# Squaring the preceding block's keys and values before copying this block's turned rows (graph layer and linear attention, one core)

## Chip, cores and metric

The kernel runs on one core of one Trainium2 chip. The metric is the device time of one execution in microseconds; less is better. Times of several runs are given as a median with the lowest and the highest.

## What is computed

The input is 3125 nodes of 256 float32 features and 50000 edges. The reference is a two-layer graph transformer; each layer adds to the nodes a message-passing term, a linear attention term and then a feed-forward term. The part that matters here is the start of layer 1:

```python
xn = _layernorm(x)                      # second norm, rows of 256
x = x + gat(xn, edge_index, W, att_src, att_dst, bias) + mix(xn)

# gat:  h = xn @ W;  a_src, a_dst = h . att_src, h . att_dst   (4 heads each)
# mix:  qkv = (xn @ w_qkv + b_qkv)  in 8 heads of 32
#       k = _ln(k, kln_g, kln_b);  v = _ln(v, vln_g, vln_b)    # over the 32 of a head
#       kv = einsum('bhnd,bhne->bhde', k, v) / HW
#       out = q @ kv, heads joined;  ret = out + xn
#       gelu(ret @ w1 + b1) @ w2 + b2 + xn
```

So every node row is normed, projected to a table row of 264 numbers for the graph attention (256 features, 8 attention terms) and to 512 numbers, the keys and the values. Each of the 16 groups of 32 keys or values is normed by its own deviation (their means are already taken out of the weights), and the product of keys and values is summed over all nodes.

## The kernel before

The 3125 nodes are 25 blocks of 125 rows (`NB` = 25, `P` = 125). The program is written per engine: each engine has its own instruction queue in an order fixed by hand, and semaphores join them. A wait stands in the queue, and what is behind it in the same queue waits too.

The stages in order: edge lists and counts, three SAGE convolutions, the first attention and feed-forward term, **the loop of second norm and projections**, a short fold of weights (L1031 to L1062), the mixing stage (L1765 to L1772, L1078), the graph attention over gathered edge rows (L627, L1798) and the last experts. The loop touched here takes some 176 us of the span.

In the loop each engine does for block b, in the order of its queue:

- VectorE, `rows_in(b)`: L998 makes the row sum `x1s`; L1000 and L1003 its mean and variance; waits for ScalarE's deviation; L1005 reciprocal; L1009 the normed rows `xls`; L1011 adds them to the residual. Then `normed(b-1)`: L1016 reduces the squares `sq` of the block before to 16 sums; waits for ScalarE's deviation; L1018 reciprocal; L1022 scales keys and values into `kvn`, also after TensorE has used the last `kvn`.
- TensorE: `rows_in(b)` turns `xls` into `psH` (L1705, two transposes); `kv_sum(b-2)` adds keys times values (L1724); `project(b)` waits for both of ScalarE's copies of the turned rows and makes the table row (L1713) into `psO`, and then keys and values (L1718 and, for the bias, L1719) into one of two banks (`kv_of(b)`). The first raises `s_proj` to 2b+1, the second to 2b+2.
- ScalarE, before the change: L1354 deviation of the rows of b; L1356 and L1357 the two copies of the turned rows (`rT` for the projections, `xlT` for the mixing stage); L1361 the Square of the keys and values of b-1, from the bank into `sq`; L1363 their deviation; L1369 and L1370 the table row of b.
- GpSimd: for block b the two elementwise passes over `kvn` (L615 scale, L617 shift), started by L1022.
- SyncE: L523 stores the table row of b, waits for its landing (L525) and gives the buffer `hs` free.

Line numbers here and below are those of the profile.

Of the kernel before, what the change touches and what calls it, by code (L numbers as in the profile page):

```python
# [15 lines left out]
NB = N // P  # L16
# [23 lines left out]
def build(nc, I, out):  # L40
# [12 lines left out]
    with ExitStack() as ctx:  # L53
# [89 lines left out]
        def blk(t, b):  # L143
            return t[:, ds(b, 1), :].rearrange("p a d -> p (a d)")
# [251 lines left out]
        def kv_of(b):  # L396

            return PS[0:P, ds(4 + b % 2, 1), :].rearrange("p a n -> p (a n)")
# [838 lines left out]
        def _(act):  # L1237
# [9 lines left out]
            for i in range(1, 7 * ND, 2):  # L1247
                b, k = divmod(i, 7)
# [100 lines left out]
            xT = lambda b: xlT[:, :, ds(b * P, P)]  # L1349
            two = lambda t: t[:, 0:KC * P].rearrange("p (c n) -> p c n", c=KC)  # L1350
            act.wait_ge(s_biases, 12 * 16)
            def rows_in(b):
                act.wait_ge(s_ln2, b * 6 + 3)
                act.activation(lst[:, 0, 8:9], lst[:, 0, 7:8], ACT.Sqrt, bias=eps[0:P, :]).then_inc(s_ln2_dev, 1)  # L1354
                act.wait_ge(s_ln2_T, b + 2)
                act.activation(rT[:, 0, 0:KC * P], psH[:, 0:KC * P], ACT.Copy).then_inc(s_ln2_T_out, 1)  # L1356
                act.activation(xT(b), two(psH), ACT.Copy).then_inc(s_ln2_T_out, 1)  # L1357

            def normed(b):
                act.wait_ge(s_proj, b * 2 + 2)  # L1360
                act.activation(sq, kv_of(b), ACT.Square).then_inc(s_kv_dev, 1)  # L1361
                act.wait_ge(s_kv_normed, b * 3 + 5)
                act.activation(ss[:, 16:32], ss[:, 0:16], ACT.Sqrt, scale=1.0 / 32, bias=eps[0:P, :]).then_inc(s_kv_dev, 1)  # L1363

            def table_rows(b):

                act.wait_ge(s_proj, b * 2 + 1)
                act.wait_ge(s_out_free, b + 1)
                act.activation(hs, psO[0:P, 0:D + 8], ACT.Copy).then_inc(s_table_row, 1)  # L1369
                act.activation(blk(asd, b), psO[0:P, D:D + 8], ACT.Copy).then_inc(s_att_out, 1)  # L1370

            act.activation(actw[:, :], eps[0:P, :], ACT.Sqrt).then_inc(s_ln2_T_out, 1)
            rows_in(0)
            table_rows(0)
            with act.Fori(1, NB) as b:
                rows_in(b)
                normed(b - 1)
                table_rows(b)
            normed(NB - 1)

            act.wait_ge(s_fold, 14)
# [514 lines left out]
```

## Time and profile before

| | |
|---|---|
| time, median of 3 runs | 2964.01 us (2955.48 to 2966.97) |
| profiled execution, its own time | 2970.97 us |
| its span | 2969.0 us, 44675 instructions |
| TensorE busy | 2321.4 us, 78% of the span |
| VectorE busy | 1553.9 us, 52% |
| ScalarE busy | 385.1 us, 13% |
| GpSimd busy | 1377.3 us, 46% |
| mean granted TensorE clock | 0.864 of 2.4 GHz |

The profile is of one execution, with every instruction's start and duration. PE is TensorE, PEld its weight loads, DVE VectorE, ACT ScalarE, POOL GpSimd and SP SyncE. Starts are microseconds from the start of the span. The granted clock is a mean over a stretch; at any moment it is 1.00 (2.4 GHz) or 0.50 (1.2 GHz).

### The profile page before, as it was taken

The page shows a single profiled execution, that of the slowest core. Times are in us where ns is not written, and L with a number is a line of the kernel's source. Part 1 is how long each engine was busy: PE and PEld are TensorE (multiplying, and loading weights), DVE is VectorE, ACT ScalarE, POOL GpSimd, SP SyncE. Part 2 cuts the span into 40 slices and gives each one's busy share as a digit, 9 for nine tenths or more (in the row PEclk, how much of TensorE's full clock was granted, in tenths as well). Part 3 has the DMA queues.
Part 4 walks back from the last instruction along what each step waited for, and adds up shares of the span by engine and source line. Part 5 has one row for each costly group of instructions (what it writes and reads, how often), then busy time and mean ns, then how long its engine had stood idle before and what let it go on. Part 6 is the DMA issues. An engine that isn't in the chain of part 4 may idle for free. (4 is left out here: it accounts for less than half of the span.)

```text
span 2969.0 us, 44675 instructions
## 1 busy us (share of the span) xinstructions
PE 2321.4 (78%) x8755; PEld 1563.6 (53%) x8756; DVE 1553.9 (52%) x4147; ACT 385.1 (13%) x964; POOL 1377.3 (46%) x1460
## 2 busy tenths in 40 slices
PE   5967788997778977777779987787666776765987
PEld 3635556665556765555555653444444444544444
DVE  6774344552334414555559526612566666665455
ACT  0000011120001111111112223321000000000222
POOL 0001777776777777775440003303777755440000
PEclk9978999998899999999989998877787777666898
DMA  1022333344333344333221010002555433330000
GB/s 50 0 81 88 117 110 111 113 117 130 111 110 114 114 133 133 109 103 89 71 65 22 5 35 19 19 3 65 128 128 130 122 95 90 79 85 5 12 16 16
DMA packets 131314, 233.48 MB, mean 79 GB/s; under 512 B 41234, under 2 KB 85154, under 8 KB 131028
## 3 DMA queue, kind: packets, MB, share of 16 engines
q0 software_dynamic: 63168, 174.18, 21.5%
q1 hardware_dynamic: 51278, 41.44, 4.5%
q10 hardware_dynamic: 16832, 17.46, 1.9%
q8 instruction: 14, 0.23, 0.0%
q14 instruction: 22, 0.18, 0.0%
HBM read 213.63 MB, written 19.36 MB: 78 GB/s over the span
## 5 line engine op out<-in xcount | busy, mean ns | idle before, releaser
L606 POOL DMA_INDIRECT G<-tab,idxc x924 | 883.1, 956 | 326.5 <-issue 262.3
L1551 PE MATMUL PS<-G,oh 128*125 x2232 | 602.0, 420 | 199.2 <-SPq L473 127.3
L1551 PEld LDWEIGHTS PS<-G,oh 128*125 128x125 f32 x2232 | 434.2, 204 | 337.2 <-issue 273.9
L857 DVE TENSOR_SCALAR oh<-iota,boff,dstf 128x125 f32<-128x125 f32 x1116 | 330.4, 362 | 469.3 <-PE PS L1551 393.1
L627 POOL DMA_INDIRECT G<-gtab,idx x392 | 405.9, 1035 | 315.7 <-issue 117.5
L1798 PE MATMUL PS<-bigq,oh 128*125 x976 | 364.1, 536 | 92.1 <-DVE oh L1118 91.6
L1798 PEld LDWEIGHTS PS<-bigq,oh 128*125 128x125 f32 x976 | 243.8, 262 | 154.2 <-issue 102.9
L1487 PE MATMUL PS<-G 128*125 128x512 bf16 (+1 forms) x812 | 172.3, 365 | 46.1 <-DVE G L768 44.7
L615 POOL TENSOR_TENSOR bigv<-bigv 125x512 f32<-125x512 f32 x25 | 35.5, 1421 | 322.3 <-DVE bigv L1022 322.3
L1487 PEld LDWEIGHTS PS<-G 128*125 x812 | 103.9, 140 | 114.7 <-issue 65.7
L1111 DVE TENSOR_TENSOR bigq<-G,bigq x122 | 150.0, 1230 | 25.6 <-issue 25.2
L768 DVE TENSOR_SCALAR G<-G 128x3126 bf16<-128x3126 f16 x116 | 120.0, 1036 | 39.3 <-PE PS L1487 39.2
L575 POOL MEMSET G<- 128x224 f32 x1 | 0.3, 284 | 232.8 <-PE PS L1498 232.8
L1091 DVE TENSOR_SCALAR bigq<-bigq,dcol (+1 forms) x122 | 44.7, 366 | 102.8 <-SPq L539 52.8
L1581 PE MATMUL PS<-bigx,wB 125*125 125x256 f32 x300 | 79.4, 429 | 22.5 <-DMA wB<-adj 12.3
L1786 PE MATMUL PS<-tabh,bigq 125*128 (+1 forms) x488 | 61.9, 188 | 44.6 <-DVE bigq L1091 42.1
L1786 PEld LDWEIGHTS PS<-tabh,bigq 125*128 (+1 forms) x488 | 41.6, 105 | 97.3 <-issue 74.4
L1118 DVE TENSOR_TENSOR oh<-iotab,dstf 128x250 f32 (+1 forms) x244 | 91.7, 412 | 1.1 <-PE PS L1798 0.5
L1618 PE MATMUL PS<-wA,rT 128*125 128x256 f32 x300 | 88.4, 419 | 3.0 <-ACT rT L1290 3.0
L1665 PE MATMUL PS<-bigk,wB 128*128 (+1 forms) x224 | 88.4, 553 | 1.2 <-ACT bigv L1305 0.9
L1673 PE MATMUL PS<-wB,G 128*125 128x256 f32 x400 | 88.2, 381 | 0.0
L1621 PE MATMUL PS<-wA,rT 128*125 128x256 f32 x300 | 85.4, 408 | 0.0
(373 smaller groups left out, 2918.6 us busy)
## 6 DMA issues: line engine op xcount, KB each, us to landing
G<-tab,idxc POOLq DMA_INDIRECT x924, 2.8
bigq<-drow SPq DMA_DIRECT2D x98, 125.0 KB
wB<-adj SPq DMA_DIRECT2D x25, 305.2 KB
G<-gtab,idx POOLq DMA_INDIRECT x392, 3.0
tab<-bigx ACTq DMA_DIRECT2D x50, 125.0 KB
xs<-in_x_dram ACTq DMA_DIRECT2D x25, 125.0 KB
gtab<-bigv SPq DMA_DIRECT2D x25, 125.0 KB
st<-gtab ACTq DMA_DIRECT2D x25, 125.0 KB
```

The source lines that it names most:

```text
L606: pool.indirect_dma_start(out=G[:, t, 0:D], out_offset=None, in_=tab[L][:, :], in_offset=bass.IndirectOffsetOnAxis(ap=idxc[:, t:t + 1], ax ...
L627: pool.indirect_dma_start(out=G[:, t % SLOTS, :], out_offset=None, in_=gtab[:, :], in_offset=bass.IndirectOffsetOnAxis(ap=idx[:, t:t + 1], ...
L768: dve.tensor_scalar(ohS[u % 2], siota, srcf[:, ds(q % NG * U + u, 1)], None, ALU.is_equal).then_inc(s_src_onehot, 1)
L857: dve.tensor_scalar(oh[:, u, :], iota[:, :], boff[:, ds(b, 1)], dstf[:, ds((q + base) % NG * U + u, 1)], ALU.add, ALU.is_equal).then_inc(s ...
L1111: dve.tensor_tensor(w[:, :, 0:D].rearrange("p u (h f) -> p u h f", h=4), G[:, ds(q % AHEAD * U, U), 0:D].rearrange("p u (h f) -> p u h f", ...
L1118: dve.tensor_tensor(oh[:, u:u + 2, :], iotab[:, ds(b % 2, 1), :].broadcast_to((128, 2, P)), dstf[:, ds(q % NG * U + u, 2)].rearrange("p (u ...
L1487: m = pe.matmul(B[k][0:P, 0:n], ohD[:, ds((q + b) % 2 * U + u, 1), :].rearrange("p a n -> p (a n)"), ohS[u % 2][:, 512 * k:512 * k + n], s ...
L1551: m = pe.matmul(sums_of(L, b), oh[:, u, :], G[:, ring(q, u), 0:D + 1].rearrange("p a d -> p (a d)"), start=first and u == 0, stop=False, s ...
L1618: pe.matmul(O, rT[:, 0, c * P:c * P + P], WrT[:, L, c, :], start=(c == 0), stop=False)
L1665: x = pe.matmul(B[m % 4][:, 0:n], w1[:, c, m * 128:m * 128 + 128], xlT[:, c, ds(g * TOK, n)], start=(c == 0), stop=(c == KC - 1))
L1786: m = pe.matmul(PS[:, ds(4 + n % 2, 1), 24 * u:24 * u + 24].rearrange("p a h -> p (a h)"), ohT[:, ds(n % 2, 1), u * ET:u * ET + ET].rearra ...
L1798: pe.matmul(S, oh[:, u, :], wh[:, ds(n % 2 * U + u, 1), :].rearrange("p a d -> p (a d)"), start=False, stop=False, skip_group_check=True). ...
```

## The change

ScalarE's two helpers are cut into four, and the loop calls them in another order. The Square of the keys and values of block b-1 (`squares`), with its wait for `s_proj`, stands behind the deviation of the rows of b and ahead of the two copies of the turned rows of b; the deviation of the keys and values (`normed`) stays behind the copies. The other engines' queues are unchanged, and so are all instructions. Behind the loop the last block's Square and deviation follow each other as before.

```diff
--- before.py
+++ after.py
@@ -1349,16 +1349,20 @@
             xT = lambda b: xlT[:, :, ds(b * P, P)]
             two = lambda t: t[:, 0:KC * P].rearrange("p (c n) -> p c n", c=KC)
             act.wait_ge(s_biases, 12 * 16)
-            def rows_in(b):
+            def row_devs(b):
                 act.wait_ge(s_ln2, b * 6 + 3)
                 act.activation(lst[:, 0, 8:9], lst[:, 0, 7:8], ACT.Sqrt, bias=eps[0:P, :]).then_inc(s_ln2_dev, 1)
+
+            def turned_rows(b):
                 act.wait_ge(s_ln2_T, b + 2)
                 act.activation(rT[:, 0, 0:KC * P], psH[:, 0:KC * P], ACT.Copy).then_inc(s_ln2_T_out, 1)
                 act.activation(xT(b), two(psH), ACT.Copy).then_inc(s_ln2_T_out, 1)
 
-            def normed(b):
+            def squares(b):
                 act.wait_ge(s_proj, b * 2 + 2)
                 act.activation(sq, kv_of(b), ACT.Square).then_inc(s_kv_dev, 1)
+
+            def normed(b):
                 act.wait_ge(s_kv_normed, b * 3 + 5)
                 act.activation(ss[:, 16:32], ss[:, 0:16], ACT.Sqrt, scale=1.0 / 32, bias=eps[0:P, :]).then_inc(s_kv_dev, 1)
 
@@ -1370,12 +1374,16 @@
                 act.activation(blk(asd, b), psO[0:P, D:D + 8], ACT.Copy).then_inc(s_att_out, 1)
 
             act.activation(actw[:, :], eps[0:P, :], ACT.Sqrt).then_inc(s_ln2_T_out, 1)
-            rows_in(0)
+            row_devs(0)
+            turned_rows(0)
             table_rows(0)
             with act.Fori(1, NB) as b:
-                rows_in(b)
+                row_devs(b)
+                squares(b - 1)
+                turned_rows(b)
                 normed(b - 1)
                 table_rows(b)
+            squares(NB - 1)
             normed(NB - 1)
 
             act.wait_ge(s_fold, 14)
```

## Rows read from the trace of the kernel before

**Rows 1.** Head of the page.

```profile
span 2969.0 us, 44675 instructions
```

**Rows 2.** Stretches: width; busy PE, PEld, DVE, ACT, POOL; clock; DMA share; GB/s.

```profile
1778.60:1936.30 157.70, 127.11 (x362) 64.23 (x362) 101.10 (x201) 48.42 (x160) 61.51 (x46) 0.88 0.06 19
...
1957.00:2060.00 103.00, 84.67 (x225) 44.90 (x223) 15.55 (x42) 16.94 (x22) 15.12 (x16) 0.75 0.13 25
...
1778.60:1792.50 13.90, 9.59 (x32) 4.79 (x32) 9.04 (x18) 4.24 (x16) 5.39 (x4) 1.00 0.06 18
```

**Rows 3.** Waits of VectorE, 1755 to 1952: total us, times, longest.

```profile
DVE bigv L1016 <- ACT bigv L1361: 35.9, 25, 4.2
```

**Rows 4.** Order of time, one block: start, duration, engine, line, operation, count.

```profile
1857.50 0.48 DVE L998 SCALAR_TENSOR_TENSOR x1s<-bigq,sel,bigx 125x256 f32 x1
...
1858.76 0.30 ACT L1354 ACTIVATE lst<-lst,eps 125x1 f32<-125x1 f32 x1 [2.02 <-DVE lst L1003]
...
1859.18 1.26 POOL L617 TENSOR_TENSOR bigv<-bigv 125x512 f32<-125x512 f32 x1
1859.28 1.30 DVE L1009 TENSOR_SCALAR xls<-x1s,lst 125x256 f32<-125x256 f32 x1
1860.62 0.42 DVE L1011 TENSOR_TENSOR bigx<-x1s,xls 125x256 f32 x1
...
1860.64 0.43 PE L1705 MATMUL PS<-ident,xls 125*128 125x125 f32 x2 [1.75 <-DVE xls L1009]
...
1860.91 0.61 PE L1724 MATMUL PS<-bigv 125*128 125x128 f32 x4
1861.11 0.38 ACT L1356 ACTIVATE rT<-PS 128x250 f32<-128x250 f32 x1 [2.06 <-PE PS L1705]
1861.38 0.38 ACT L1357 ACTIVATE bigk<-PS 128x250 f32 x1
1861.64 0.60 ACT L1361 ACTIVATE bigv<-PS 125x512 f32 x1
...
1861.89 2.12 PE L1713 MATMUL PS<-wA,rT 128*125 128x264 f32 x4 [0.37 <-ACT bigk L1357]
1862.28 0.69 DVE L1016 TENSOR_REDUCE bigv<-bigv 125x16 f32<-125x512 f32 x1 [1.24 <-ACT bigv L1361]
1863.00 0.31 ACT L1363 ACTIVATE bigv<-bigv,eps 125x16 f32<-125x16 f32 x1 [0.75 <-DVE bigv L1016]
...
1864.42 0.48 DVE L998 SCALAR_TENSOR_TENSOR x1s<-bigq,sel,bigx 125x256 f32 x1
```

**Rows 5.** Order of time, TensorE, projections at the high clock.

```profile
1854.97 1.15 PE L1713 MATMUL PS<-wA,rT 128*125 128x264 f32 x4 [0.37 <-ACT bigk L1357]
...
1857.77 1.12 PE L1719 MATMUL PS<-bigv,ones 1*125 1x512 f32 x2
```

**Rows 6.** Order of time, TensorE, a block that meets the low clock.

```profile
1848.05 2.12 PE L1713 MATMUL PS<-wA,rT 128*125 128x264 f32 x4 [0.37 <-ACT bigk L1357]
...
1852.52 1.12 PE L1719 MATMUL PS<-bigv,ones 1*125 1x512 f32 x2
...
1853.72 0.43 PE L1705 MATMUL PS<-ident,xls 125*128 125x125 f32 x2
```

**Rows 7.** Waits of SyncE's queue, 1755 to 1952.

```profile
SPq L525 <- DMA gtab<-bigv: 58.0, 25, 2.3
```

**Rows 8.** One line each: duration ns min/median/max, first and last start.

```profile
L998 DVE SCALAR_TENSOR_TENSOR x1s<-bigq,sel,bigx x25: 465/476/485, 1760.5 to 1926.7; 125x256 f32 x24, 125x256 f32<-125x256 f32 x1
...
L1009 DVE TENSOR_SCALAR xls<-x1s,lst x25: 411/1302/1307, 1762.3 to 1928.5; 125x256 f32<-125x256 f32 x25
...
L1361 ACT ACTIVATE bigv<-PS x25: 597/605/606, 1771.7 to 1936.3; 125x512 f32 x24, 125x512 f32<-125x512 f32 x1
```

**Rows 9.** Order of time, TensorE, block 0.

```profile
1764.18 2.12 PE L1713 MATMUL PS<-wA,rT 128*125 128x264 f32 x4 [0.74 <-ACT bigk L1357]
...
1769.62 1.12 PE L1719 MATMUL PS<-bigv,ones 1*125 1x512 f32 x2
```

## Prediction

> **What bounds the kernel now.** I read the busy shares and the clock by stage first, then the waits, then the instructions in order of time over one block of the loop. The profiled execution spans 2969.0 us [rows 1] and took 2971.0 us, so 2 us lie around the span; the median of the runs is 2964.0, so its own terms are taken over as they are and the offset of 7 us is kept. The loop of second norm and projections, with 25 blocks, starts at 1760.5 [rows 8] and its last projection ends at 1936.3 [rows 8]. In its steady part TensorE is busy 127.1 of 157.7 us (81%), VectorE 101.1 (64%), ScalarE 48.4 (31%), GpSimd 61.5 (39%), at a mean granted clock of 0.88 [rows 2]. No engine is full. What sets the order is a ring of waits across engines: VectorE's reduction of the squares (L1016) waited for ScalarE's Square (L1361) 25 times, 35.9 us in all [rows 3]. That is the wait which the change is about.
>
> The ring is seen in one block [rows 4]. I count from the start of L998 at 1857.50. VectorE makes the sum and the statistics, ScalarE the deviation (L1354, 1.26 to 1.56), VectorE the normed rows (L1009, 1.78 to 3.08) and their sum (L1011, 3.12 to 3.54). TensorE turns the rows (L1705, 3.14 to 3.57), ScalarE copies them twice (L1356 at 3.61, L1357 at 3.88) and only then squares the block before (L1361, 4.14 to 4.74). VectorE, free since 3.54, starts L1016 at 4.78 after 1.24 us idle. Then L1363, L1018 and L1022 follow each other, and the next L998 starts at 6.92. The period is 6.92 us, and the same number stands between most blocks, from the second on.
>
> The other ring is TensorE's. At the high clock its projections run from L1713 at 1854.97 to the end of L1719 at 1858.89, 3.92 us [rows 5]; the next turn of rows starts at 1860.64, after 1.75 us idle. In the blocks that meet a stretch at the low clock L1713 starts at 1848.05 and L1719 ends at 1853.64, 5.59 us; the next L1705 starts at 1853.72, so TensorE is then as late as VectorE [rows 6]. Roughly every second block is of this kind. TensorE's mean clock of 0.88 is these stretches at 1.2 GHz between stretches at 2.4 GHz; from 1778.6 to 1792.5 it was 1.00 throughout [rows 2].
>
> **The change, part by part.** Nothing is computed that wasn't computed before, and no transfer is added. In the loop the Square of block b-1 is moved ahead of two copies of block b. Its duration, 0.60 us, stays. The instructions that it passes are L1356 and L1357, 0.38 us each. What is new is that ScalarE now meets the wait for the end of L1719 of block b-1 before the wait for L1705 of block b; behind it are queued both copies, for them L1713, and behind those everything of the block.
>
> Where does the Square start now? It needs ScalarE free (after L1354, at 1.56) and L1719 of the block before. At the high clock L1713 starts at 4.39 [rows 4] and L1719 ends 3.92 us later, at 8.31; less the new period of 5.68 (below) that is 2.63. So the Square runs from about 2.67 to 3.27, in a hole that ScalarE had, and the copy at 3.61 isn't touched: the margin is 0.3 us. Cost nothing; without that margin it costs what it lacks.
>
> What is gained: L1016 can start when VectorE is through with L1011, at 3.54 instead of 4.78, a gain of 1.24. The next step must also move up: L1363 is queued behind L1357 on ScalarE. L1016 ends at 4.23, L1357 at 4.26 by its record, but the Square now follows it 0.26 after its start [rows 4], so L1363 can go at 4.14 at the earliest. It goes at about 4.26 instead of 5.50: the bounds are 1.22 to 1.24, and I take 1.24. L1022 needs TensorE to be through with the sum over block b-2 (L1724, 3.41 to 4.02), long before 5.05, where it would start. So the period becomes 6.92 - 1.24 = 5.68 us. TensorE's own ring at the high clock is 3.92 + 1.42 = 5.34, where 1.42 is from L1719's end through the Square (0.04 + 0.60), the two copies (0.27 + 0.38) and the 0.13 to L1713: it fits into 5.68, with 0.34 to spare. ScalarE's store buffer must be free for L1369; the longest wait for the store's landing was 2.3 us [rows 7], far below the period. L1369 waits for L1713, which takes 1.15 [rows 5] from 4.39, and L1369 and L1370 are over before 6.2; the next L1354 is wanted at 5.68 + 1.26 = 6.94.
>
> In the ring there remains the piece from L1022 over GpSimd's two instructions to L1009. L1009 takes 1.30 us as a rule and 0.41 at the least [rows 8], in the first two blocks, where GpSimd is still idle; it ends 0.14 after L617 [rows 4]. All of this keeps its distance from L1022, so 0.9 us of it stays in each period, in the old order and the new.
>
> The ends of the loop: at the start TensorE is late. L1719 of block 0 ends at 1770.74 and its Square began at 1771.7 [rows 8, 9], so the most that it can gain is 0.90; for block 1 TensorE is still the later ring, and the two together give 0.9. Then blocks 2 to 22 give 21 x 1.24 = 26.0. L998 of block 24 comes 26.9 us earlier. Behind it, the last block met a low stretch; at the high clock its L1713 comes at 4.39 and its L1719 ends 3.92 later, 8.31 after L998, where the last Square waited until 1936.3, 9.5 after the last L998 at 1926.7 [rows 8]. That gives up to 1.2 more. Sum: 26.9 + 1.2 = 28.1 us. The fold, the mixing stage and the gathers wait for the loop's end and come earlier by as much; I cost them at nothing, but the mixing stage (1957 to 2060) ran at a mean clock of 0.75 [rows 2], and where its low stretches fall may move by some 4 us either way.
>
> The sum rests on the clock. With the period at 5.68 TensorE's hole before L1705 shrinks from 1.75 to 0.5 us, beside 0.37 before L1713; from 1778.6 to 1792.5, with both holes at full size, the clock held [rows 2], and the block of [rows 6], like that at 1861.89 in [rows 4], began behind a 1.75 us hole. I take it that it then holds at 2.4 GHz for the loop's steady part. The Trainium skill (TensorE: Matmul & The Clock Gate, Part 1: The HAM clock gate) says that the low clock is the default state and that activity releases it; by that rule a denser loop keeps the high clock and the sum is 28, where a rule that left the pattern alone would give 15 (the second case below).
>
> **The rivals.** *A, the forecast: ring shortened, clock holds:* 2964 - 28 = 2936. For it: the 1.24 us idle in 22 blocks, ended by L1361 alone. Against: the margin of 0.3 us for the Square.
>
> *B, the low stretches stay in every second block.* There TensorE's ring is 5.59 + 1.42 = 7.01, in the others 5.34 to 5.68. The pair takes 12.4 to 12.7 instead of 13.84, a gain of 0.57 to 0.72 per block, over 24 blocks 14 to 17 us: 2947 to 2950. For it: that is the pattern of before. Against: the shrunk hole.
>
> *C, slower: the Square stands in front of the copies and the clock stays low.* A block at the low clock, as block 0, takes 6.56 us from L1713 at 1764.18 to L1719's end [rows 9]; with 1.42 the ring is 8.0 against 6.92, over 24 blocks +26 us: 2990. It decides from about half of the blocks: 5.68(1 - p) + 8.0p = 6.92 gives p = 0.53. Against it: TensorE would have to lose its clock while it is busier. The Trainium skill (TensorE: Matmul & The Clock Gate, Part 1, Architectural detail) calls ScalarE's queue strictly first-in first-out; by that the copies can't pass a waiting Square, and at the low clock alone it makes the move cost 0.1 us a block (7.01 against 6.92).
>
> *D, the time doesn't move:* another wait ends at the same moment, above all L1363 behind L1357 or L1369, or what is gained is given back by low stretches in the mixing stage: 2955 to 2970. Against it: L1016's end and L1357's fall together in my count, so at most tenths are lost.
>
> **How the numbers follow.** A has 0.78, B 0.12, D 0.06, C 0.04. The time is A's, 2936. A's own range is 2928 to 2944: bounds of 1.22 to 1.24 per block, the last block's 1.2, 4 us of the mixing stage's clock, and the spread of the runs. The range for 8 in 10 reaches into B: 2927 to 2951. A measurement of this kernel can tell about 0.5%, 15 us, from no change. A is faster by more (28); of B half is (14 to 17); D is same; C slower. Faster 0.85, same 0.11, slower 0.04.
>
> **What would show it.** In the changed kernel's profile L1016's idle time before it, put down to the Square, should fall from 35.9 to under 8 us, the first and the last block's; the L998 starts should be 5.68 apart; VectorE's wait should no longer stand ahead of L1016; TensorE's idle time before L1705 should be 0.5; the granted clock of the loop should be above 0.95; and the last Square should start near 1908. It is wrong if L1356 starts right behind the Square in most blocks (TensorE's ring leads), if L1363 waits for ScalarE rather than for L1016, or if the clock of the loop is at 0.88 or less. The mixing stage should keep its 103 us; if it doesn't, the clock there has moved.

## The result, and the profile after

| | before | changed |
|---|---|---|
| median | 2964.01 us (11 runs, 2955.48 to 2971.20) | 2953.76 us (11 runs, 2946.13 to 2957.06) |
| span of the profiled execution | 2969.0 us | 2944.1 us |
| first to last start of L998 | 166.2 us | 151.9 us |
| mean period of blocks 2 to 24 | 6.92 us | 6.33 us |

The ratio is 0.9963, with an interval of 0.9950 to 0.9977. The kernel became 10 us faster (7 to 15), under the 0.5% that I had set as the bound of a clear gain. I had forecast 28 us, and the median lies above my range of 2927 to 2951. The ratios here and below are to the kernel before as it ran beside each kernel; its medians there were 2960.57 to 2964.20.

The spans differ by 24.9 us, more than the medians. Of this 14.3 us are in the loop. It began 3.4 us earlier, before anything that was changed, and from the last start of L998 to the end it is 1042.3 against 1035.1 us. That last stretch was 1041.3 and 1032.5 us in two further kernels in the old order (below), so it differs by that much between executions, and only the loop is compared here. Its 14.3 us lie inside the interval of the medians.

The head of the changed kernel's page, as [rows 1]:

```profile
span 2944.1 us, 44675 instructions
```

Its stretches, with the columns of [rows 2], the steady part of the loop first and then the mixing stage:

```profile
1774.00:1909.00 135.00, 117.06 (x346) 58.96 (x345) 94.99 (x193) 48.12 (x151) 56.70 (x42) 0.88 0.07 20
...
1940.00:2043.00 103.00, 82.22 (x244) 45.04 (x242) 19.85 (x55) 17.48 (x22) 20.44 (x22) 0.83 0.17 35
```

TensorE is busy 87% of the steady loop where it was 81%, and its mean granted clock is 0.88 as before. The reader should stop at that number: it was to be above 0.95.

The waits that answer to [rows 3], of ScalarE and of VectorE, 1750 to 1952. In the changed kernel L1363 is the Square (L1361 before), L1367 its deviation, L1713 the turn of rows (L1705), L1721, L1726 and L1727 the projections (L1713, L1718, L1719), L1358 and L1359 the copies (L1356, L1357), L1373 the table row (L1369):

```profile
ACT bigv L1363 <- PE PS L1727: 51.9, 25, 3.4
```

```profile
DVE bigv L1016 <- ACT bigv L1363: 24.3, 13, 4.7
```

The Square now waits for the end of the projections in all 25 blocks, and VectorE waits for the Square in 13 blocks instead of 25.

One block at the high clock, in order of time, to be laid beside [rows 4]:

```profile
1833.61 0.48 DVE L998 SCALAR_TENSOR_TENSOR x1s<-bigq,sel,bigx 125x256 f32 x1
...
1835.21 1.12 PE L1727 MATMUL PS<-bigv,ones 1*125 1x512 f32 x2
...
1836.51 0.60 ACT L1363 ACTIVATE bigv<-PS 125x512 f32 x1 [1.34 <-PE PS L1727]
1836.74 0.42 DVE L1011 TENSOR_TENSOR bigx<-x1s,xls 125x256 f32 x1
...
1836.76 0.43 PE L1713 MATMUL PS<-ident,xls 125*128 125x125 f32 x2 [0.43 <-DVE xls L1009]
...
1837.14 0.69 DVE L1016 TENSOR_REDUCE bigv<-bigv 125x16 f32<-125x512 f32 x1
1837.23 0.38 ACT L1358 ACTIVATE rT<-PS 128x250 f32<-128x250 f32 x1
1837.50 0.38 ACT L1359 ACTIVATE bigk<-PS 128x250 f32 x1
1837.86 0.31 ACT L1367 ACTIVATE bigv<-bigv,eps 125x16 f32<-125x16 f32 x1
...
1839.28 0.48 DVE L998 SCALAR_TENSOR_TENSOR x1s<-bigq,sel,bigx 125x256 f32 x1
```

This is the forecast block. The Square starts 2.90 after L998 and is over before the copy; L1016 follows L1011 and has no idle time; the next L998 comes after 5.67 us. TensorE's hole before the turn of rows is 0.43 instead of 1.75.

Two blocks on, with a low stretch:

```profile
1843.67 2.12 PE L1721 MATMUL PS<-wA,rT 128*125 128x264 f32 x4 [0.37 <-ACT bigk L1359]
...
1844.88 0.48 DVE L998 SCALAR_TENSOR_TENSOR x1s<-bigq,sel,bigx 125x256 f32 x1
...
1848.12 1.12 PE L1727 MATMUL PS<-bigv,ones 1*125 1x512 f32 x2
...
1849.16 0.43 PE L1713 MATMUL PS<-ident,xls 125*128 125x125 f32 x2
...
1849.41 0.60 ACT L1363 ACTIVATE bigv<-PS 125x512 f32 x1 [2.74 <-PE PS L1727]
...
1849.91 0.38 ACT L1358 ACTIVATE rT<-PS 128x250 f32<-128x250 f32 x1
1850.04 0.69 DVE L1016 TENSOR_REDUCE bigv<-bigv 125x16 f32<-125x512 f32 x1 [1.61 <-ACT bigv L1363]
...
1852.18 0.48 DVE L998 SCALAR_TENSOR_TENSOR x1s<-bigq,sel,bigx 125x256 f32 x1
```

The projections run from 1843.67 to 1849.24, 5.57 us. ScalarE has waited 2.74 us for them, VectorE 1.61 us for the Square. The copy starts 0.75 us after the start of the turn of rows, where in the block above it started 0.47 after that: it stood behind the Square. From L998 to L998 it is 7.30 us. From block 2 on, 12 of the 22 periods are 5.59 to 5.67 us and 10 are 6.97 to 7.36 us; together 139.2 us against 152.3 before. The first two periods together are 12.7 against 13.9. Of the ten long periods the first is 6.97 us, the five that follow a short one are 7.28 to 7.36, and the four that follow a long one are 7.06 or 7.07.

### The profile page after: what moved, and what is told of

It reads as the page before. It is cut to its first block and busy times, and to the rows that moved or that the text cites. A ratio compares the mean times of both kernels' runs of the same rounds, so it can differ in the third digit from the quotient of the medians.

```text
span 2944.1 us, 44675 instructions
## 1 busy us (share of the span) xinstructions
PE 2306.3 (78%) x8755; PEld 1552.6 (53%) x8756; DVE 1552.2 (53%) x4147; ACT 387.1 (13%) x964; POOL 1377.7 (47%) x1460
## 5 line engine op out<-in xcount | busy, mean ns | idle before, releaser
L1806 PE MATMUL PS<-bigq,oh 128*125 x976 | 355.4, 526 | 90.8 <-DVE oh L1118 90.6
```

The costliest lines, as they stand in the source:

```text
L1806: pe.matmul(S, oh[:, u, :], wh[:, ds(n % 2 * U + u, 1), :].rearrange("p a d -> p (a d)"), start=False, stop=False, skip_group_check=True). ...
```

## The experiments

My theory after the result: the change does what the sum says, and what failed is the clock; the low stretches go on coming and each costs about 1.6 us, since TensorE now leads in a block that meets one. The rivals: the long blocks are set by something other than TensorE; or the clock takes no part and a denser loop has a cost of its own.

Periods are distances of successive L998 (L999 where lines moved by one), from block 2 on; the loop is from the first to the last.

| | loop, us | periods, us | median, us | ratio to before |
|---|---|---|---|---|
| changed kernel, again | 151.8 | 5.59 to 5.66, ten of 6.97 to 7.36 | 2950.60 | 0.9954 (0.9935 to 0.9973) |
| e1_fill | 147.2 | one 7.62, the rest 6.00 | 2943.04 | 0.9944 (0.9927 to 0.9962) |
| e12_onerow | 163.8 | ten 5.95, twelve 7.41 to 7.66 | 2963.60 | 1.0000 (0.9985 to 1.0015) |
| e3_split | 144.2 | 5.60, five 7.08, one 6.71 | 2937.22 | 0.9924 (0.9907 to 0.9941) |
| e4_nobias_after | 137.7 | 5.60, four 6.3 | 2929.15 | 0.9897 (0.9872 to 0.9922) |
| e5_nobias_before | 164.7 | one 7.17, the rest 6.92 | 2956.71 | 0.9984 (0.9965 to 1.0002) |
| e6_dense | 138.0 | 5.60 | 2934.97 | 0.9909 (0.9876 to 0.9942) |
| e10_dense_before | 166.2 | 6.92 | 2962.44 | 0.9994 (0.9975 to 1.0012) |
| e7_split_fill | 135.7 | 5.60 | 2932.63 | 0.9898 (0.9862 to 0.9934) |
| e8_dense_split | 136.3 | 5.60 | 2929.51 | 0.9881 (0.9847 to 0.9916) |

**The changed kernel again.** 

> The changed kernel itself once more, to see how far its loop differs between executions. Theory 1 (how many blocks meet a low stretch depends on where the stretches fall): the loop from first to last L998 differs from 151.9 by some us, high blocks stay at 5.60 to 5.66 and low ones at 7.0 to 7.4. Theory 2 (the pattern is fixed): 151.9 within 1 us.

The loop took 151.8 us, with the same low blocks in the same places. The pattern did not wander between these two executions, as my first guess here had it; their spans, 2944.1 and 2951.6 us, differ outside the loop.

**TensorE out of the way, both orders.** In the changed kernel and in the one before, the bias matmul is left out. Keys and values then lack their bias, so these two kernels don't compute the reference and serve as probes only.

```diff
                 for c in range(KC):
-                    pe.matmul(kv_of(b), ..., start=(c == 0), stop=False)
-                pe.matmul(kv_of(b), ones[:, :], bkv, start=False, stop=True).then_inc(s_proj, 1)
+                    m = pe.matmul(kv_of(b), ..., start=(c == 0), stop=(c == KC - 1))
+                m.then_inc(s_proj, 1)
```

> The changed kernel without the bias matmul (L1727), so keys and values lack their bias; 1.1 us of TensorE less in each block. Theory 1 (TensorE leads in low blocks only): low blocks fall by about 1 us, from 7.06 to about 6.0, high ones stay at 5.6 to 5.7; the loop is 10 us or more shorter than in the changed kernel, though TensorE has a longer hole and may be low more often. Theory 2 (the low blocks are long because the other engines wait for something else): the low blocks stay at 7.0 to 7.3.

> The kernel before without the bias matmul, the partner of the run before this. Theory 1 (before the change VectorE's wait for the Square behind both copies sets 6.92 us in every block, whatever the clock): the period stays 6.92 us and the loop is shorter by at most 2 us. Against the run before this one it then shows what the change is worth when TensorE is out of the way: 20 to 28 us. Theory 2 (TensorE also sets the period before the change): the loop is shorter by 0.1 us and more per block.

The loop is 164.7 us in the old order and 137.7 in the new: 27.0 us, and the medians differ by 27.6. That is the gain of the forecast, in a kernel in which TensorE is 1.1 us per block less loaded. Before the change that load was worth nothing: 6.92 us with it and without it. What the pair does not tell is whether TensorE was in the way by its load or by its clock. The low periods fell to 6.3 where I expected about 6.0. All four follow a short one, so they answer to the 7.28 to 7.36 of the changed kernel, and the fall is the 1 us that I expected. There were fewer of them: with less work on TensorE the mean clock rose from 0.89 to 0.94 in the new order, and from 0.88 to 0.89 in the old one (all from 1774 to 1895).

**One more matmul in the hole.**

```diff
                 pe.matmul(kv_of(b), ones[:, :], bkv, start=False, stop=True).then_inc(s_proj, 1)
+                pe.matmul(psA[0:P, :], rT[:, 0, 0:P], Wkv[:, 0, :], start=True, stop=True)
```

> The changed kernel, with one more float32 matmul of 125 x 512 (0.47 us at the high clock) behind L1727 of each block, into a bank that nobody reads; it fills TensorE's hole of 0.43 to 0.73 us before L1713. Theory 1 (the clock falls because of that hole, and what was missed is only the clock): the low stretches go, L998 starts stand 5.6 to 5.7 us apart in nearly all blocks, the loop is 10 to 14 us shorter than in the changed kernel. Theory 2 (the low stretches come whether or not that hole is filled): as many low blocks as before, each longer by the added matmul, 7.5 to 8.2 us apart; the loop is 5 to 10 us longer than in the changed kernel.

The loop with more work in it is 4.7 us shorter. The stretch from 1774 to 1895 of this kernel, and beneath it that of the changed kernel:

```profile
1774.00:1895.00 121.00, 113.59 (x363) 55.79 (x362) 89.84 (x181) 43.84 (x140) 53.27 (x41) 1.00 0.07 21
```

```profile
1774.00:1895.00 121.00, 104.79 (x311) 52.30 (x309) 85.42 (x172) 43.69 (x137) 51.30 (x38) 0.89 0.07 20
```

The clock is 1.00 throughout, and no block behind the first of 7.62 us is long. I had named 5.6 to 5.7 as the period and it is 6.00: the added matmul is two instructions in the trace and took 1.12 us by its record, not the 0.47 that I had counted. From 1774 to 1895 TensorE waits for the copies alone (7.4 us) and never for VectorE, so TensorE's ring sets these 6.00 us.

**The same matmul with one row.** It has the same 512 columns and nearly the same duration (1.02 us by its record, where that of 128 rows had 1.12), but one row of ones by one row of bias instead of 128 rows.

```diff
+                pe.matmul(psA[0:P, :], ones[:, :], bkv, start=True, stop=True)
```

> The counterpart of e1_fill: the changed kernel with one more float32 matmul of 512 columns behind each L1727, equally long, but of one row (ones by bias) instead of 128 rows. Theory 1 (one-row matmuls do not help to hold the clock): low stretches stay, high blocks about 6.0 us apart as in e1_fill, low ones 7.6 us and more, loop over 155 us against 147.2 for e1_fill. Theory 2 (it is only the filled hole that holds the clock, whatever the rows): blocks of 6.0 throughout, loop 147 us as in e1_fill.

```profile
1774.00:1895.00 121.00, 114.34 (x322) 57.37 (x322) 80.23 (x162) 38.98 (x126) 48.61 (x36) 0.87 0.06 19
```

TensorE is busy for 114.3 of 121 us, as in e1_fill with 113.6, and its clock is 0.87 where that was 1.00. The loop is 16.6 us longer than there, and the whole gain of the change is gone (ratio 1.0000). A busy share from the profile does not foretell the clock here. The two kernels differ in one matmul alone, in its rows and with them in the numbers that it multiplies; the next run changes the rows by another matmul.

**The bias with 125 rows.** If that is the cause, then the kernel's own bias matmul has a part in it. It is given 125 rows, made once ahead of the loop.

```diff
+            pe.matmul(psA[0:P, :], ones[:, :], bkv, start=True, stop=True).then_inc(s_prepT, 1)   # ahead of the loop
...
+            act.wait_ge(s_prepT, 4)
+            act.activation(kb[:, :], psA[0:P, :], ACT.Copy, scale=1.0 / P).then_inc(s_prepT, 1)
...
-                pe.matmul(kv_of(b), ones[:, :], bkv, start=False, stop=True).then_inc(s_proj, 1)
+                if isinstance(b, int) and b == 0:
+                    pe.wait_ge(s_prepT, 5)
+                pe.matmul(kv_of(b), ones128[0:P, 0:P], kb[:, :], start=False, stop=True).then_inc(s_proj, 1)
```

> The changed kernel with another form of the bias matmul: instead of one row of ones by one row of bias it multiplies 125 rows of ones by 125 rows of bias/125, the same 512 columns in float32 and so the same 1.12 us; the rows are made once ahead of the loop. Theory 1 (the one-row matmul, although the profile counts it as busy, does not help to hold the clock): the low stretches go, L998 starts stand 5.6 to 5.7 us apart throughout, the loop from the first to the last L998 takes about 138 us instead of 151.9. Theory 2 (the clock goes by time without any matmul, so the form is the same to it): the pattern of the changed kernel stays, 148 to 155 us.

> The kernel before with the bias matmul of e6_dense (125 rows for one, same duration). Theory 1 (before the change VectorE's ring sets every block, so the clock is worth nothing there, and the change is worth its full 1.24 to 1.3 us per block once the clock holds): 6.92 us in all steady blocks, the loop from first to last L998 within 2 us of 164.7, the whole time within 8 us of the kernel before; e6_dense is then faster than this by 24 to 30 us. Theory 2 (the held clock alone shortens the old order too): steady blocks under 6.85 us, and the change is worth less than 20 us.

The changed kernel with it, 1774 to 1895, and its block in order of time (L1733 is the bias matmul, L1717 the turn of rows, L1364 the Square):

```profile
1774.00:1895.00 121.00, 99.74 (x344) 53.36 (x342) 95.90 (x195) 47.47 (x150) 59.10 (x44) 1.00 0.08 23
```

```profile
1854.67 1.02 PE L1733 MATMUL PS<-kb,ones 125*125 125x512 f32 x2
...
1855.87 0.60 ACT L1364 ACTIVATE bigv<-PS 125x512 f32 x1 [1.15 <-PE PS L1733]
1856.29 0.43 DVE L1012 TENSOR_TENSOR bigx<-x1s,xls 125x256 f32 x1
1856.31 0.43 PE L1717 MATMUL PS<-ident,xls 125*128 125x125 f32 x2 [0.62 <-DVE xls L1010]
...
1856.63 0.68 DVE L1017 TENSOR_REDUCE bigv<-bigv 125x16 f32<-125x512 f32 x1
```

TensorE is now busy 82% of the stretch, less than the 87% of the changed kernel and the 94% of e12_onerow, it still has a hole of 0.62 us before the turn of rows, and its clock is 1.00. All 22 periods are 5.60, the loop is 138.0 us, the median 2934.97. In the old order the same edit changes no time: 6.92 us, 166.2 us, 2962.44. Nor does it hold the clock there throughout. A block of that kernel (L1709 is the turn of rows), and two stretches, the one used above and the end of the loop:

```profile
1806.48 0.43 PE L1709 MATMUL PS<-ident,xls 125*128 125x125 f32 x2 [1.94 <-DVE xls L1010]
```

```profile
1774.00:1895.00 121.00, 90.46 (x279) 48.92 (x277) 79.11 (x160) 37.07 (x123) 47.29 (x35) 0.92 0.06 19
```

```profile
1852.00:1928.00 76.00, 51.73 (x180) 27.86 (x179) 49.62 (x100) 22.94 (x78) 29.65 (x22) 1.00 0.06 19
```

Up to 1852 its clock was 0.87, behind that 1.00, with the same instructions and the hole of 1.94 us at full size; why it changed there stays open. So over 1774 to 1895 the clock is 0.88 in the kernel before, 0.89 with the new order alone, 0.92 with the 125 rows alone, and 1.00 with both. The rows of the bias matmul have a part in it, and the order has one too, by the hole or by something that goes with it: 76 us at 1.00 with the full hole speak against the hole by itself. Why rows matter no run shows.

With the 125-row bias in both orders the reordering is worth 28.1 us in the loop and 27.5 us between the medians (25, if each is taken against the kernel before that ran beside it), and without it 14.3 and 10.3.

**The copies split.** The projections wait for the first copy, the next turn of rows for the second.

```diff
-                pe.wait_ge(s_ln2_T_out, b * 2 + 3)    # ahead of the projections
+                pe.wait_ge(s_ln2_T_out, b * 2 + 2)
...
+                pe.wait_ge(s_ln2_T_out, b * 2 + 1)    # ahead of the turn of rows
```

> The changed kernel, but TensorE's projections wait for the first of the two copies alone, and its next turn of rows for the second. Theory 1 (in low blocks TensorE's ring, in which the Square and both copies stand, sets the period of 7.06 us): low blocks fall by 0.27 us to about 6.8, high blocks stay at 5.60 to 5.66; with some 10 low blocks the loop is 2 to 3 us shorter. Theory 2 (the low blocks are set by something outside this ring, such as VectorE or the store): no change in any block.

In the length of a low block the first theory came out, in the size of the whole it missed: the loop is 7.7 us shorter where I expected 2 to 3. There are six low blocks (five of 7.08 and the first of 6.71) in place of ten, and the clock is 0.93. Each of the five follows a short one, so 7.08 answers to the 7.28 to 7.36 of the changed kernel, and 6.71 to its 6.97: 0.2 to 0.3 us less. One of them (L1722 and L1728 are the first and the last of the projections):

```profile
1839.81 0.37 ACT L1359 ACTIVATE bigk<-PS 128x250 f32 x1
1840.04 1.42 PE L1722 MATMUL PS<-wA,rT 128*125 128x264 f32 x4
...
1841.52 0.48 DVE L998 SCALAR_TENSOR_TENSOR x1s<-bigq,sel,bigx 125x256 f32 x1
...
1845.83 0.60 ACT L1363 ACTIVATE bigv<-PS 125x512 f32 x1 [2.76 <-PE PS L1728]
...
1848.60 0.47 DVE L998 SCALAR_TENSOR_TENSOR x1s<-bigq,sel,bigx 125x256 f32 x1
```

The projections start 1.48 us ahead of L998, before the second copy is over, and not 1.21 as at 1843.67 in the changed kernel; the Square that waits for their end, and with it the next L998, come that much earlier. From 1774 to 1895 VectorE waits for the Square 8.0 us in 6 waits:

```profile
DVE bigv L1016 <- ACT bigv L1363: 8.0, 6, 1.4
```

The path of such a low block thus goes through the turn of rows, the copy, the projections at the low clock, the Square, L1016 and the rest of VectorE's chain, and the second copy was on it. A low block right behind another did not occur here. Why the low stretches come less often isn't settled; TensorE works a little differently spread in time, and no run takes that apart.

**Combinations.** e7_split_fill is the split with a matmul of 128 rows and 256 columns; e8_dense_split is the split with the bias of 125 rows.

> The changed kernel with the projections waiting for the first copy alone, as in e3_split, and with half of the added matmul of e1_fill, 256 columns behind each block's L1727. Theory 1 (what e1_fill gained by the clock it lost in part to a longer TensorE ring, 6.00 instead of 5.6): all blocks at the high clock and 5.6 to 5.75 us apart, loop 138 to 141 us. Theory 2 (256 columns are not enough to hold the clock): low blocks of about 7.3 us remain, loop 143 us or more.

> e6_dense and e3_split together. Theory 1: as e6_dense, blocks 5.6 us apart, loop about 137 us, no faster than e6_dense since VectorE's ring leads. Theory 2 (the shorter TensorE ring leaves a longer hole, and the clock falls again in places): a few low blocks, loop 140 to 145 us.

Both have 22 periods of 5.60 us and a clock of 1.00. e8_dense_split has the lowest median of the kernels that compute the reference: 2929.51 us, ratio 0.9881 to before; the intervals of e7_split_fill and e6_dense overlap with its own. Its loop is 136.3 us against 138.0, and that difference is in the first blocks. VectorE's ring leads in all of these at 5.60 us.

## Why the prediction was wrong, step by step

- **The ring and its gain: right.** L1016's idle time is gone in the high blocks, the period there is 5.59 to 5.67 against a forecast of 5.68, and L1363 behind the copies (L1367 now) costs nothing. e6_dense against e10_dense_before gives 28.1 us, but between the first and the last L998, for which my sum had 26.9; its other 1.2 lay behind. Blocks 2 to 24 gave 29.1 us, 1.32 each and not 1.24, since L1016 starts 0.34 after the start of the instruction before it (1856.63 and 1856.29) and doesn't wait for its recorded 0.43; the first two blocks lost 1.0 where I had a gain of 0.9. So the agreement with 28 is in part luck.
- **The Square fits into ScalarE's hole: right at the high clock.** The margin of 0.3 us was 0.12 in the block shown (1837.11 to 1837.23): the Square started 0.18 us after the recorded end of the projections, for which I had 0.04, and the period before was 5.60.
- **"I take it that it then holds at 2.4 GHz": this is the step that failed.** The mean clock in the loop is 0.88 and not above 0.95. So L1016's idle time behind the Square fell to 24.3 us and not under 8, and the last Square started at 1920.5 and not near 1908. I argued from the hole before the turn of rows, which did shrink, from 1.75 to 0.43 to 0.73 us, and from a TensorE that is busier, without a look at what kept it busy. With the one-row bias matmul and this hole the low stretches stayed. Either was enough to mend it in the new order: e1_fill closes the hole by a matmul of 128 rows and keeps the one-row matmul, e6_dense gives the bias rows and keeps the hole, and both have 1.00. e12_onerow, which closes the hole by one more one-row matmul, has 0.87.
- **The price of a low block: nearly right, in rival B.** I gave TensorE's ring as 7.01 us, and a low block behind another took 7.06 or 7.07. One behind a short block took 7.28 to 7.36, since there the path leads from the projections through the Square into VectorE's chain (1849.41 to 1852.18, 2.77 us) and not only to the copies. Ten blocks of 22 were low where B had every second of 24, and the loop's gain is 14.3 where B had 14 to 17, so a price too low and a count too high partly cancel. B's 2947 to 2950 lies below both medians, 2953.76 and 2950.60, and inside the interval of 7 to 15 us. I gave B a chance of 0.12 and A 0.78. Since the pattern of before was on the page, and the only argument for a change of it was mine, B was worth at least as much as A.
- **The rule that I leaned on.** The Trainium skill (TensorE: Matmul & The Clock Gate, Part 1: The HAM clock gate) says that activity releases the low clock. The traces agree where the added matmul had 128 rows (0.89 to 1.00), not where it had one (0.87, at the same busy share of 94%).
- **The rule against the change.** The Trainium skill (TensorE: Matmul & The Clock Gate, Part 1, Architectural detail) calls ScalarE's queue strictly first-in first-out. The trace agrees: in the low block the copy at 1849.91 stood behind the Square and came 0.28 us later after the turn of rows than in the high block. The ten low blocks took 7.18 us in the mean, 0.26 more than the 6.92 of the old order, where I had 0.1.
- **The mixing stage** ran at a mean clock of 0.83 where it had 0.75. That stretch and all behind it vary between executions by more than was left to explain.

## What to carry to other kernels

Before counting a shortened wait on one engine, work out every ring at both of TensorE's clock levels, and give the level that the profile shows the larger chance. If the clock of a dense loop dips for no visible reason, look for matmuls of one row, such as a bias by a row of ones, and for holes beside them. Giving this one 125 rows left its duration at 1.02 us against 1.12 and was worth 14 us to the reordered loop: 16.0 in blocks 2 to 24, less 2.2 in the first two. It was worth nothing to the old order, in which TensorE did not lead.

## What the runs showed of the hardware

- Two added matmuls of the same 512 columns and of 1.12 and 1.02 us went with different clocks: 128 rows, 1.00; one row, 0.87, at 94% busy in both. The bias matmul with 125 rows for one took the clock from 0.89 to 1.00 in the new order and from 0.88 to 0.92 in the old one.
- Taking work off TensorE raised its clock in the new order: without the one-row matmul 0.94 instead of 0.89. In the old order it was 0.89 instead of 0.88.
- L1009 took 1.30 us beside GpSimd's L617 at the high clock, and in the low block it started later against L617 and took 1.07:

```profile
1846.56 1.27 POOL L617 TENSOR_TENSOR bigv<-bigv 125x512 f32<-125x512 f32 x1
...
1846.90 1.07 DVE L1009 TENSOR_SCALAR xls<-x1s,lst 125x256 f32<-125x256 f32 x1
```

  Both times it ended 0.14 us after L617. The Trainium skill (SBUF — State Buffer, SBUF: two separate sides) describes a port pair shared by VectorE, in its two-port modes, and GpSimd, which the one that starts first holds for its whole instruction while the other is blocked; by that rule L1009 simply waits L617 out, and the trace agrees in when it ends. No row shows in which mode L1009 ran. Some 0.9 us of each period of 5.60 would be the most to gain there, an estimate from its 1.30 against 0.41 in the first two blocks; no run here tried it.
